# One root for the latents' two layer norms, context halves normalised ahead of the weight split, and the second batch's norms one key sooner: a two-layer Perceiver on eight cores

## The chip, the cores and the metric

The kernel runs as one program on all eight NeuronCores of one Trainium2 chip (trn2; cores 0 to 3 on one die, 4 to 7 on the other). The metric is the device time in microseconds (us) of the slowest core. The kernel before took 784.19 us as the median of three runs (783.63 to 785.77). All rows below come from one profiled execution of it.

## The reference, cut to what matters

Six blocks are added to a stream `x` of 8 batches x 64 latents x 256 channels. Every block reads a layer norm of `x` without gain:

```python
x = x + _L0_xattn_ref(_layernorm(x), ctx_1024, cos, sin, ln_lat_g, ln_lat_b, ln_ctx_g, ln_ctx_b, Wq, Wkv, Wo, bo)
x = x + _L0_attn_ref(_layernorm(x), ...)
x = x + _L0_ffn_ref(_layernorm(x), ...)     # 8 experts
x = x + _L1_xattn_ref(_layernorm(x), ctx_1024, ctx_1024, ...)
x = x + _L1_attn_ref(_layernorm(x), ...)
x = x + _L1_ffn_ref(_layernorm(x), ...)     # 8 experts
```

The change touches only the first block, and there only its start:

```python
lat = layer_norm(latents, ln_lat_g, ln_lat_b)    # latents are themselves _layernorm(x): two norms in a row
ctx = layer_norm(context, ln_ctx_g, ln_ctx_b)    # 8 x 1024 x 256
q = lat @ Wq                                     # 16 heads of 64
k, v = split(ctx @ Wkv);  k = apply_rope(k, cos, sin)
attn = softmax(clip(q @ k.T / 8, -11, 11));  out = (attn @ v) @ Wo + bo
```

Both norms of the latents use eps = 1e-5. With v the variance of a row of `x`, the first norm scales by r1 = (v+eps)^-0.5, its result has the variance v*r1^2, and the second scales by r2 = (v*r1^2+eps)^-0.5.

## The kernel before, in words

Every core computes the first cross-attention whole, for all 8 batches, and after it works on its own latents. `cross_attention_0` holds an instruction list for each engine. Only semaphores tie the engines together, and each engine works through its own list in order, so the order of the work is written out by hand.

The inputs come over SyncE's queue in this order: the columns of small parameters, `x`, two halves of the first context (`raw`, a view of `room`), the query weights `wq` and key weights `wk` (both in the buffer `keys`), the rope tables, `wv`, `wo`. Then follows, for each engine:

- VectorE (DVE): statistics of `x` (L169, L172), the latents' variance (L174), statistics of the first context half (L603); then L707 to L712, which turn the first root into the second and multiply the two; `lat` normalised (L714, four instructions, written into the buffer `mix`); statistics of the second half (L603, L607, L609); then for each of two halves `context_norm` (L614, four tiles) and `split_key_weights` (L699, the low part of half of `wk`). After that it goes through `START`.
- GpSimd (POOL): the roots of the latents (L208, twice) and of the context (L438) as powers of -0.5; the low part of each rounded context half (L461, `z_lo`); then the sum of the two rope products of each key, in `add_key` (L455).
- ScalarE (ACT): `latT` (L492), the rounded key weights (L496, two instructions, which wait for `wk`), the rounded context halves (`round_context`, L509, each waits for `z_normed`); then `START`.
- TensorE (PE): transposes of `lat` (L784), then `START`: queries (L802), transposes of the normalised context (`turn_context`, L795), projected keys (`project_key`, L213 to L215, six 512-column products a half of K), offsets (L777).

`START` is one list of parts that all four engines walk: `q` 0 to 7 are the query projections, `turn` the four pieces of the transposed first context, `key` n the n-th piece of projected keys (eight make the first unit of work), `kbias` and `vbias` offsets, `stats` 0 and 1 and `norm` 0 and 1 the statistics and norms of the second batch's context halves. Each part means something else on each engine. For a key, PE projects it, ACT copies its swapped halves (L523, L524), DVE makes the two rope products (`kcos` L631, `ksin` L633) and POOL adds them (L455). For `q` 7 ACT also loads the table of the exponential (L563). After the list comes the steady loop of 16 units (two a batch) of 8 tiles: score (L825), clip (L642), exponential (L532, L533), split (L650), the next keys, and the weighted sum of the context (`weigh`, L213 to L215 on `p_hi` and `z_hi`). `project_key` n waits until key n-2 has been read by `kcos`, `score` of the first tile waits for all eight keys, and `weigh` of a tile for its split.

After the first cross-attention come self-attention, experts, the second cross-attention, the spiral layer and experts; from there on the weights stream in from memory.

Of the kernel before, what the change touches and what calls it, by code (L numbers as in the profile page):

```python
# [17 lines left out]
P = 128  # L18
B, N, D, S, H = 8, 64, 256, 1024, 16
T = B * N  # L20
TT = T // P
KT = D // P
ST = S // P
EPS = 1e-5
# [14 lines left out]
ALU = mybir.AluOpType  # L39
# [122 lines left out]
        nc.tensor.matmul(bank[:, 0:P], ident[:], ident[:], start=True, stop=True)  # L162


def norm_stats(nc, step, src, work):

    parts, tiles = src.shape[0], work.tiles
    for t in range(tiles):
        last = nc.vector.bn_stats(work.stats[0:parts, t, :], src[:, t, :])  # L169
    step.link(last)  # L170
    for t in range(tiles):
        last = nc.vector.bn_aggr(work.mv[0:parts, t, :], work.stats[0:parts, t, :])  # L172
    step.link(last)
    nc.vector.tensor_scalar(work.var[0:parts, :], work.mv[0:parts, :, 1], EPS, None, ALU.add).then_inc(work.var_ready, 1)  # L174
    work.norms += 1


# [26 lines left out]
def norm_roots(nc, pool, work, half, norms):  # L204

    for n in range(norms):
        pool.wait_ge(work.var_ready, n + 1)
        nc.gpsimd.tensor_tensor(out=work.rstd[:], in0=work.var[:], in1=half[:, 0:work.tiles], op=ALU.pow).then_inc(work.rstd_ready, 1)  # L208
# [53 lines left out]
def cross_attention_0(own, nc, A, sb, sem, c):  # L262


    x, ident, ps = c.x, c.ident, c.ps
# [15 lines left out]
    q = sb("q", [P, NPAIR, B, N], own)  # L281
# [28 lines left out]
    rden_few = sb("rden_few", [P, 4], own)  # L310
    rden_rows = nc.dram_tensor("rden_rows", [UNITS, 8, N], F32, kind="Internal").ap()
    den_rows = nc.dram_tensor("den_rows", [UNITS, 8, N], F32, kind="Internal").ap()
    lat_scale = sb("lat_scale", [P, TT], own)
    lat_work = NormWork(sb, sem, "lat", own, TT)
    ctx_work = NormWork(sb, sem, "ctx", own, ST)

# [42 lines left out]
    def key_ahead(u, t):  # L359
# [5 lines left out]

    START = (("q", 0), ("q", 1), ("turn", (0, 0)), ("kbias", 0), ("q", 2), ("turn", (0, 1)), ("q", 3), ("key", 0), ("turn", (1, 0)), ("key", 1),
             ("key", 2), ("turn", (1, 1)), ("q", 4), ("key", 3), ("kbias", 1), ("key", 4), ("stats", 0), ("q", 5), ("key", 5), ("stats", 1),
             ("q", 6), ("key", 6), ("q", 7), ("key", 7), ("norm", 0), ("vbias", 0), ("key", 8), ("norm", 1), ("key", 9))

    with nc.Block() as block:  # L370
        @block.sync
# [50 lines left out]
        @block.gpsimd  # L422
        def _(pool):
            step = Chain(pool, pool_step)
            step.link(nc.gpsimd.memset(c.half[:], -0.5))
            step.link(nc.gpsimd.memset(ident[:], 0.0))
            step.link(nc.gpsimd.affine_select(out=ident[:], in_=ident[:], compare_op=ALU.not_equal, fill=1.0,
                                              base=0, pattern=[[-1, P]], channel_multiplier=1))
            step.link(nc.gpsimd.memset(ones[:], 1.0))
            pool.sem_inc(consts_made, 1)  # L430
            for i in range(2):
                nc.gpsimd.memset(z_hi[i][:, :, 0:1].bitcast(F32), 1.0)
                nc.gpsimd.memset(z_lo[i][:, :, 0:1].bitcast(F32), 0.0)
            norm_roots(nc, pool, lat_work, c.half, 2)

            def context_root(b):
                pool.wait_ge(ctx_work.var_ready, b + 1)
                nc.gpsimd.tensor_tensor(out=ctx_work.rstd[:], in0=ctx_work.var[:], in1=c.half[:], op=ALU.pow).then_inc(ctx_work.rstd_ready, 1)  # L438

            def queries(u):  # L440

                b, g = u // 2, u % 2
                if u >= 2:
                    pool.wait_ge(score_mm, (u - 1) * ST)
                shape = [P, HALF, 2, N]
                nc.gpsimd.tensor_tensor(out=qblk[u % 2][:], in0=q[:, g * HALF:(g + 1) * HALF, b, :].unsqueeze(2).to_broadcast(shape),
                                        in1=pair_mask[:].unsqueeze(1).unsqueeze(3).to_broadcast(shape), op=ALU.mult).then_inc(qblk_ready, 1)

            def add_key(u, t):
                n = u * ST + t  # L450
                pool.wait_ge(key_sin, n + 1)
                if t % HALF == 0 and u >= 2:

                    pool.wait_ge(score_mm, (u - 2) * ST + HALF * (t // HALF + 1))
                nc.gpsimd.tensor_tensor(out=keys[u % 2][:, t % HALF, (t // HALF) * HS:(t // HALF + 1) * HS],  # L455
                                        in0=kcos[t % 2][:], in1=ksin[t % 2][:], op=ALU.add).then_inc(key_ready, 1)

            context_root(0)
            for hf in range(2):
                pool.wait_ge(z_rounded, hf + 1)  # L460
                nc.gpsimd.tensor_tensor(out=z_lo[0][:, halves(hf), 1:], in0=raw[:, halves(hf), 1:],  # L461
                                        in1=z_hi[0][:, halves(hf), 1:].bitcast(F32), op=ALU.subtract).then_inc(z_split, 1)
            for part, i in START:
                if part == "key":
                    add_key(i // ST, i % ST)
                    if i == HALF:
                        pool.wait_ge(q_act, HALF)
                        queries(0)
                if (part, i) == ("stats", 1):
                    context_root(1)  # L470
            step.link(nc.gpsimd.memset(c.head_mask[:], 1.0))
            for sign, base in ((1, 0), (-1, 15)):
                step.link(nc.gpsimd.affine_select(out=c.head_mask[:], in_=c.head_mask[:], compare_op=ALU.is_ge, fill=0.0,
                                                  base=base, pattern=[[-16 * sign, 8]], channel_multiplier=sign))
            for u in range(UNITS):
                for t in range(ST):
                    if t == 0 and u + 1 < UNITS:
                        queries(u + 1)
                    if u % 2 == 1 and t == 3 and u // 2 + 2 < B:
                        context_root(u // 2 + 2)  # L480
                    if key_ahead(u, t):
                        add_key(*key_ahead(u, t))

        @block.scalar
        def _(act):
# [65 lines left out]
            for part, i in START:  # L551
                if part == "q":
                    act.wait_ge(q_mm, i + 1)
                    nc.scalar.copy(q[:, i].rearrange("p b n -> p (b n)"), q_ps[i % 4]).then_inc(q_act, 1)
                if part == "turn":
                    keep_turned(0, *i)
                if part == "kbias":
                    keep_key_bias(i)
                if (part, i) == ("q", 3):
                    act.wait_ge(rope_loaded, 32)  # L560
                    nc.scalar.activation(sinT[0:64], sinT[0:64], ACT.Copy, scale=-1.0).then_inc(sin_signed, 1)
                if (part, i) == ("q", 7):
                    nc.scalar.activation(one_exp[:], c.half[:, 0:1], ACT.Exp)  # L563
                if part == "key":
                    swap_key(i // ST, i % ST)
                if part == "vbias":
                    act.wait_ge(wvo_loaded, 32)
                    nc.scalar.activation(first_row[:], wv[0:1, 0, :], ACT.Copy, scale=c.col("L0_xattn_ln_ctx_g")[0:1]).then_inc(row_ready, 1)
# [17 lines left out]
        def _(dve):  # L586
# [110 lines left out]
            def split_key_weights(k):  # L697
                dve.wait_ge(wk_rounded, k + 1)
                nc.vector.scalar_tensor_tensor(out=wk_lo[:, k, :], in0=wk[:, k, :], scalar=c.col("L0_xattn_ln_ctx_g", k),  # L699
                                               in1=wk_hi[:, k, :].bitcast(F32), op0=ALU.mult, op1=ALU.subtract).then_inc(wk_split, 1)  # L700

            norm_stats(nc, step, x, lat_work)
            context_stats(0, 0)

            var, rstd = lat_work.var, lat_work.rstd
            dve.wait_ge(lat_work.rstd_ready, 1)
            nc.vector.tensor_copy(lat_scale[:], rstd[:])  # L707
            step.link(nc.vector.tensor_tensor(out=var[:], in0=lat_work.mv[:, :, 1], in1=rstd[:], op=ALU.mult))
            step.link(nc.vector.tensor_tensor(out=var[:], in0=var[:], in1=rstd[:], op=ALU.mult))
            nc.vector.tensor_scalar(var[:], var[:], EPS, None, ALU.add).then_inc(lat_work.var_ready, 1)  # L710
            dve.wait_ge(lat_work.rstd_ready, 2)
            step.link(nc.vector.tensor_tensor(out=lat_scale[:], in0=lat_scale[:], in1=rstd[:], op=ALU.mult))  # L712
            for t in range(TT):
                last = nc.vector.tensor_scalar(lat[:, t, :], x[:, t, :], lat_work.mv[:, t, 0:1], lat_scale[:, t:t + 1], ALU.subtract, ALU.mult)  # L714
            last.then_inc(lat_ready, 1)
            context_stats(0, 1)
            for hf in range(2):
                context_norm(0, halves(hf))
                split_key_weights(hf)
            for part, i in START:  # L720
                if part == "turn":
                    turned_rests(0, *i)
# [1411 lines left out]
```

## Time and profile before

| | |
|---|---|
| median of three runs | 784.19 us |
| the profiled execution, its own time | 785.71 us |
| its span, slowest core (7) | 784.0 us |
| spans of the eight cores | 776.6 to 784.0 us |
| PE / DVE / ACT / POOL busy, share of the span | 94% / 70% / 52% / 29% |
| granted TensorE clock, mean | 0.995 to 0.999 |

How to read it: the span runs from a core's first to its last instruction, each core by its own zero. Busy shares are means over stages with different limits, so a change at the start has to be read in the timeline of the start, and what follows shows whether a shift there is handed on to the end.

### The profile page before, as it was taken

The numbers are of one execution on the slowest core, as the hardware profiler recorded it, in microseconds if no ns is written. First come the engines' busy times: TensorE is split into PE (matmuls) and PEld (weight loads), VectorE is DVE, ScalarE is ACT, GpSimd is POOL, SyncE is SP. The second block draws the span as 40 slices with busy tenths as digits, with TensorE's granted clock in tenths as the row PEclk, the third lists the DMA queues.
The fourth block names the chain that finished last, engine by engine and source line by source line (L and its number), as shares of the span: only waits on it lengthen the run. The fifth ranks groups of instructions, "written<-read, shape, count | busy, mean of one in ns | idle before, by whom it ended". The sixth has DMA issues, their size and how long they took to land. (4 is left out here: it accounts for less than half of the span.)

```text
span 784.0 us, 11974 instructions; the slowest of 8 cores (776.6 to 784.0 us)
## 1 busy us (share of the span) xinstructions
PE 739.4 (94%) x4314; PEld 584.4 (75%) x4314; DVE 549.9 (70%) x1091; ACT 411.3 (52%) x729; POOL 225.1 (29%) x237
## 2 busy tenths in 40 slices
PE   2999999999999999999999999999989899979897
PEld 1567888888888888888888888887775566657844
DVE  5679899899879979969988996765575533324333
ACT  3666667666655875746676675665212322210331
POOL 2453344353334444324334432341042000000000
PEclk9999999999999999999999999999999999999999
DMA  8410100110010020010001001000089986992900
GB/s 251 126 44 1 52 8 3 27 36 8 8 55 8 2 60 8 1 55 9 8 8 55 8 8 55 7 1 8 8 227 311 300 279 227 302 320 75 333 27 4
DMA packets 56202, 65.27 MB, mean 83 GB/s; under 512 B 14968, under 2 KB 48200, under 8 KB 56016
## 3 DMA queue, kind: packets, MB, share of 16 engines
q1 hardware_dynamic: 56144, 64.52, 27.0%
q8 instruction: 34, 0.56, 0.3%
q14 instruction: 24, 0.20, 0.1%
HBM read 64.38 MB, written 0.13 MB: 82 GB/s over the span
## 5 line engine op out<-in xcount | busy, mean ns | idle before, releaser
L455 POOL TENSOR_TENSOR keys<-kcos,ksin 128x512 f32<-128x512 f32 x128 | 167.7, 1310 | 302.0 <-DVE ksin L633 302.0
L532 ACT ACTIVATE p_hi<-clipped 128x512 fp32r<-128x512 f32 x128 | 81.1, 634 | 169.6 <-DVE clipped L642 169.6
L825 PEld LDWEIGHTS ps<-qblk,keys 128*128 128x128 f32 x1024 | 132.9, 191 | 15.6 <-POOL keys L455 2.5
L825 PE MATMUL ps<-qblk,keys 128*128 128x128 f32 x1024 | 136.1, 276 | 1.6 <-POOL keys L455 1.6
L642 DVE TENSOR_SCALAR clipped<-ps 128x512 f32<-128x512 f32 x128 | 87.5, 683 | 48.0 <-PE ps L825 47.1
L213 PE MATMUL ps<-zT_hi,wk_hi 128*128 128x512 f32 x256 | 112.5, 439 | 2.0 <-DVE kcos L631 1.8
L213 PE MATMUL ps<-p_hi,z_hi 128*128 128x512 f32 x256 | 103.0, 402 | 1.6 <-ACT mix L546 1.2
L214 PE MATMUL ps<-p_lo,z_hi 128*128 128x512 f32 x256 | 101.8, 398 | 0.0
L215 PE MATMUL ps<-p_hi,z_lo 128*128 128x512 f32 x256 | 101.6, 397 | 0.0
L631 DVE SCALAR_TENSOR_TENSOR kcos<-ps,kbias,cosT 128x512 f32<-128x512 f32 x128 | 94.8, 740 | 8.8 <-ACT ksin L524 8.8
L215 PE MATMUL ps<-zT_hi,wk_lo 128*128 128x512 f32 x256 | 100.4, 392 | 0.0
L214 PE MATMUL ps<-zT_lo,wk_hi 128*128 128x512 f32 x256 | 100.3, 392 | 0.0
L650 DVE TENSOR_TENSOR p_lo<-ps,p_hi 128x512 fp32r<-128x512 f32 x128 | 87.2, 682 | 13.7 <-ACT ps L533 13.7
L633 DVE SCALAR_TENSOR_TENSOR ksin<-ksin,kbias_swap,sinT 128x512 f32<-128x512 f32 x128 | 95.5, 746 | 0.0
L523 ACT COPY ksin<-ps 64x512 f32<-64x512 f32 x128 | 74.8, 584 | 8.1 <-PE ps L215 3.3
L533 ACT ACTIVATE ps<-clipped 128x512 f32<-128x512 f32 x128 | 74.9, 585 | 0.0
L524 ACT COPY ksin<-ps 64x512 f32<-64x512 f32 x128 | 74.0, 578 | 1.5
L213 PEld LDWEIGHTS ps<-p_hi,z_hi 128*128 128x128 f32 x256 | 48.1, 188 | 15.4 <-issue 4.2
L215 PEld LDWEIGHTS ps<-p_hi,z_lo 128*128 128x128 f32 x256 | 48.2, 188 | 11.8
L213 PEld LDWEIGHTS ps<-zT_hi,wk_hi 128*128 128x128 f32 x256 | 48.5, 190 | 10.5 <-DVE kcos L631 3.2
L215 PEld LDWEIGHTS ps<-zT_hi,wk_lo 128*128 128x128 f32 x256 | 48.0, 188 | 10.7
L214 PEld LDWEIGHTS ps<-p_lo,z_hi 128*128 128x128 f32 x256 | 48.1, 188 | 10.3
(335 smaller groups left out, 935.6 us busy)
## 6 DMA issues: line engine op xcount, KB each, us to landing
room<-in_ctx SPq DMA_DIRECT2D x11, 1024.0 KB, 6.8
x_rawT<-in_ctx_T SPq DMA_DIRECT2D x8, 1024.0 KB, 11.4
up_a<-in_L_ffn_w SPq DMA_DIRECT2D x8, 512.0 KB, 10.3
down_a<-in_L_ffn_w SPq DMA_DIRECT2D x8, 512.0 KB, 11.4
x_raw<-in_ctx SPq DMA_DIRECT2D x4, 1024.0 KB, 12.4
up_a<-in_L_ffn_W SPq DMA_DIRECT2D x3, 1024.0 KB, 12.1
down_a<-in_L_ffn_W SPq DMA_DIRECT2D x3, 1024.0 KB, 10.9
up_c<-in_L_ffn_W SPq DMA_DIRECT2D x3, 1024.0 KB, 14.9
```

The costliest lines, as they stand in the source:

```text
L213: nc.tensor.matmul(out, w[0], m[0], start=start, stop=False)
L214: nc.tensor.matmul(out, w[0], m[1], start=False, stop=False)
L215: return nc.tensor.matmul(out, w[1], m[0], start=False, stop=stop)
L455: nc.gpsimd.tensor_tensor(out=keys[u % 2][:, t % HALF, (t // HALF) * HS:(t // HALF + 1) * HS], in0=kcos[t % 2][:], in1=ksin[t % 2][:], op= ...
L523: nc.scalar.copy(ksin[t % 2][0:64], keys_ps[t % 2][64:128])
L532: nc.scalar.activation(p_hi[n % NH][:], clipped[n % 2][:], ACT.Exp, scale=DH ** -0.5)
L533: nc.scalar.activation(score_ps[t % 2], clipped[n % 2][:], ACT.Exp, scale=DH ** -0.5).then_inc(exp_done, 1)
L631: nc.vector.scalar_tensor_tensor(out=kcos[t % 2][:], in0=keys_ps[t % 2], scalar=kbias[:, pair:pair + 1], in1=cosT[:, at], op0=ALU.add, op1 ...
L633: nc.vector.scalar_tensor_tensor(out=ksin[t % 2][:], in0=ksin[t % 2][:], scalar=kbias_swap[:, pair:pair + 1], in1=sinT[:, at], op0=ALU.add ...
L642: nc.vector.tensor_scalar(clipped[n % 2][:], score_ps[t % 2], top, -top, ALU.min, ALU.max).then_inc(clip_done, 1)
L650: nc.vector.tensor_tensor(out=p_lo[n % NH][:], in0=score_ps[t % 2], in1=p_hi[n % NH][:].bitcast(F32), op=ALU.subtract).then_inc(p_split, 1)
L825: last = nc.tensor.matmul(score_ps[t % 2][:, j * P:(j + 1) * P], keys[u % 2][:, j, t * P:(t + 1) * P], qblk[u % 2][:, j].rearrange("p a n ...
```

## The change

- `norm_stats` gets an argument `twice`. With it the variance is turned into v*(1+eps)+eps^2, whose power -0.5 is r1*r2, so one root takes the place of two. L707 to L712 and the buffer `lat_scale` go, `norm_apply` writes `lat`.
- DVE normalises both context halves, then splits the two halves of the key weights; before, norm and split took turns.
- POOL waits for both normalised halves (`z_normed`, 2) ahead of its first `z_lo`.
- In `START` the second batch's norms move one key ahead: `norm` 0 from behind `key` 7 to ahead of it, `norm` 1 from behind `key` 8 to ahead of it and of `vbias`. ACT's first exponential with its table load moves from behind the copy of `q` 7 to behind that of `q` 6.

```diff
-def norm_stats(nc, step, src, work):
+def norm_stats(nc, step, src, work, twice=False):
...
+    if twice:
+        nc.vector.tensor_scalar(work.var[0:parts, :], work.mv[0:parts, :, 1], 1.0 + EPS, EPS * EPS, ALU.mult, ALU.add).then_inc(work.var_ready, 1)
+    else:
+        nc.vector.tensor_scalar(work.var[0:parts, :], work.mv[0:parts, :, 1], EPS, None, ALU.add).then_inc(work.var_ready, 1)
...
-             ("q", 6), ("key", 6), ("q", 7), ("key", 7), ("norm", 0), ("vbias", 0), ("key", 8), ("norm", 1), ("key", 9))
+             ("q", 6), ("key", 6), ("q", 7), ("norm", 0), ("key", 7), ("norm", 1), ("vbias", 0), ("key", 8), ("key", 9))
...
-            norm_roots(nc, pool, lat_work, c.half, 2)
+            norm_roots(nc, pool, lat_work, c.half, 1)
...
             context_root(0)
+            pool.wait_ge(z_normed, 2)
             for hf in range(2):
...
-                if (part, i) == ("q", 7):
+                if (part, i) == ("q", 6):
                     nc.scalar.activation(one_exp[:], c.half[:, 0:1], ACT.Exp)
...
-            norm_stats(nc, step, x, lat_work)
+            norm_stats(nc, step, x, lat_work, twice=True)
             context_stats(0, 0)
-
-            var, rstd = lat_work.var, lat_work.rstd
-            dve.wait_ge(lat_work.rstd_ready, 1)
-            nc.vector.tensor_copy(lat_scale[:], rstd[:])
-            step.link(nc.vector.tensor_tensor(out=var[:], in0=lat_work.mv[:, :, 1], in1=rstd[:], op=ALU.mult))
-            step.link(nc.vector.tensor_tensor(out=var[:], in0=var[:], in1=rstd[:], op=ALU.mult))
-            nc.vector.tensor_scalar(var[:], var[:], EPS, None, ALU.add).then_inc(lat_work.var_ready, 1)
-            dve.wait_ge(lat_work.rstd_ready, 2)
-            step.link(nc.vector.tensor_tensor(out=lat_scale[:], in0=lat_scale[:], in1=rstd[:], op=ALU.mult))
-            for t in range(TT):
-                last = nc.vector.tensor_scalar(lat[:, t, :], x[:, t, :], lat_work.mv[:, t, 0:1], lat_scale[:, t:t + 1], ALU.subtract, ALU.mult)
-            last.then_inc(lat_ready, 1)
+            norm_apply(nc, dve, lat, x, lat_work).then_inc(lat_ready, 1)
             context_stats(0, 1)
             for hf in range(2):
                 context_norm(0, halves(hf))
-                split_key_weights(hf)
+            for k in range(KT):
+                split_key_weights(k)
```

## Rows read from the trace of the kernel before

**Rows 1.** Spans and granted clock of the cores: cores 6 and 7.

```profile
core 6: 777.4 us, clock 0.997
core 7: 784.0 us, clock 0.995
```

**Rows 2.** Busy time by stage, core 7: stretch, its length, PE, PEld, DVE, ACT, POOL, clock, DMA, GB/s.

```profile
64.00:128.00 64.00, 63.72 (x342) 52.74 (x343) 58.91 (x104) 43.57 (x77) 25.15 (x20) 1.00 0.07 20
```

**Rows 3.** Timeline, DVE, core 7, start: start us, us, line, out<-in, count [idle before <-releaser].

```profile
11.13 0.15 DVE L707 COPY lat_scale<-lat_rstd 128x4 f32<-128x4 f32 x1
...
13.08 1.38 DVE L714 TENSOR_SCALAR mix<-x,lat_mv,lat_scale 128x256 f32<-128x256 f32 x4
...
18.41 1.38 DVE L614 TENSOR_SCALAR room<-room,ctx_mv,ctx_rstd 128x256 f32<-128x256 f32 x4 [1.75 <-POOL ctx_rstd L438]
...
20.90 3.41 DVE L614 TENSOR_SCALAR room<-room,ctx_mv,ctx_rstd 128x256 f32<-128x256 f32 x4
```

**Rows 4.** Timeline, POOL, core 7: the first low part, and the second batch's root.

```profile
21.15 2.35 POOL L461 TENSOR_TENSOR z_lo<-room,z_hi 128x1020 fp32r<-128x1020 f32 x1 [2.78 <-ACT z_hi L509]
...
49.61 1.65 POOL L438 TENSOR_TENSOR ctx_rstd<-ctx_var,half 128x8 f32<-128x8 f32 x1 [0.90 <-DVE ctx_var L609]
```

**Rows 5.** Timeline, ACT, core 7, start, and the table load.

```profile
17.95 2.19 ACT L496 ACTIVATE wk_hi<-keys,cols 128x1024 fp32r<-128x1024 f32 x2 [0.59 <-DMA keys<-in_wk_pairs]
20.05 1.03 ACT L509 CAST z_hi<-room 128x1020 fp32r<-128x1020 f32 x1
24.34 1.04 ACT L509 CAST z_hi<-room 128x1020 fp32r<-128x1020 f32 x1 [3.26 <-DVE room L614]
25.29 1.07 ACT L554 COPY q<-ps 128x512 f32<-128x512 f32 x2
...
50.15 1.28 ACT L563 ACT_TABLE_LOAD   x1
```

**Rows 6.** Timeline, PE, core 7, start.

```profile
17.41 5.99 PE L802 MATMUL ps<-mix,keys 128*128 128x512 f32 x8 [0.87 <-ACT mix L492]
...
24.80 1.99 PE L802 MATMUL ps<-mix,keys 128*128 128x512 f32 x4
27.71 0.63 PE L795 MATMUL ps<-ident,room 128*128 128x128 f32 x4 [0.93 <-DVE zT_lo L666]
```

**Rows 7.** DMA issues, core 7: KB each, median us from issue (2.80) to landing.

```profile
keys<-in_wq_pairs SPq DMA_DIRECT2D x1, 1024.0 KB, 11.7
```

**Rows 8.** Timeline, DVE, core 7, end of the list and first tile.

```profile
52.86 0.75 DVE L631 SCALAR_TENSOR_TENSOR kcos<-ps,kbias,cosT 128x512 f32<-128x512 f32 x1 [2.01 <-ACT ksin L524]
...
54.19 2.36 DVE L614 TENSOR_SCALAR room<-room,ctx_mv,ctx_rstd 128x256 f32<-128x256 f32 x4
...
61.39 0.68 DVE L642 TENSOR_SCALAR clipped<-ps 128x512 f32<-128x512 f32 x1
63.26 0.69 DVE L650 TENSOR_TENSOR p_lo<-ps,p_hi 128x512 fp32r<-128x512 f32 x1 [1.19 <-ACT ps L533]
```

**Rows 9.** Timeline, PE, core 7, first scores, key 11 and first weighted sum.

```profile
55.80 1.16 PE L825 MATMUL ps<-qblk,keys 128*128 128x128 f32 x8 [0.49 <-POOL keys L455]
...
60.87 0.53 PE L213 MATMUL ps<-zT_hi,wk_hi 128*128 128x512 f32 x1 [1.04 <-DVE kcos L631]
...
64.00 0.51 PE L213 MATMUL ps<-p_hi,z_hi 128*128 128x512 f32 x1 [0.42 <-DVE p_lo L650]
```

**Rows 10.** Timeline, core 6: the second rounded half on ACT.

```profile
23.53 1.04 ACT L509 CAST z_hi<-room 128x1020 fp32r<-128x1020 f32 x1 [2.73 <-DVE room L614]
```

**Rows 11.** Timeline, core 6: first instruction of self-attention on DVE.

```profile
568.86 1.41 DVE L169 BATCH_NORM_STATS2 sa_stats<-x 128x6 f32<-128x256 f32 x4 [0.33 <-PEq L370]
```

**Rows 12.** Timeline, core 7: the same instruction.

```profile
569.69 1.41 DVE L169 BATCH_NORM_STATS2 sa_stats<-x 128x6 f32<-128x256 f32 x4 [0.33 <-PEq L370]
```

**Rows 13.** Timeline, PE, core 2: its first query projections.

```profile
17.55 5.15 PE L802 MATMUL ps<-mix,keys 128*128 128x512 f32 x8 [0.87 <-ACT mix L492]
```

**Rows 14.** Timeline, PE, core 4: the same.

```profile
17.22 6.42 PE L802 MATMUL ps<-mix,keys 128*128 128x512 f32 x8 [0.87 <-ACT mix L492]
```

More of the change, by code:

```diff
@@ L173, in norm_stats @@
     step.link(last)
-    nc.vector.tensor_scalar(work.var[0:parts, :], work.mv[0:parts, :, 1], EPS, None, ALU.add).then_inc(work.var_ready, 1)
+    if twice:
+        nc.vector.tensor_scalar(work.var[0:parts, :], work.mv[0:parts, :, 1], 1.0 + EPS, EPS * EPS, ALU.mult, ALU.add).then_inc(work.var_ready, 1)
+    else:
+        nc.vector.tensor_scalar(work.var[0:parts, :], work.mv[0:parts, :, 1], EPS, None, ALU.add).then_inc(work.var_ready, 1)
     work.norms += 1
@@ L312, in cross_attention_0 @@
     den_rows = nc.dram_tensor("den_rows", [UNITS, 8, N], F32, kind="Internal").ap()
-    lat_scale = sb("lat_scale", [P, TT], own)
     lat_work = NormWork(sb, sem, "lat", own, TT)
```

## The prediction, made before the changed kernel was run

> **What bounds the kernel now.** I read the spans of the cores first, then busy time by stage, then the timelines of the start, engine by engine. Core 7 is the slowest, 784.0 us [rows 1], so the sum is made on it. From 64 us on TensorE is busy 63.72 of 64 us [rows 2]: it never waits, and the work there is not touched. So the change can act only ahead of 64 us, and what it saves there is a shift of all that follows. That such a shift is handed on can be read by setting two cores side by side: core 7 rounds its second context half 0.81 us behind core 6 (24.34 against 23.53), and begins self-attention 0.83 us behind it (569.69 against 568.86) [rows 5, 10 to 12]. Some 545 us of attention neither absorb nor stretch a lag. The weights of the later stages are asked for only from there on, so they shift too.
>
> At the start the reader should follow one chain backwards. TensorE's second transpose of the context, at 27.71, waits for VectorE's low part [rows 6], that for ScalarE's copy of the first transpose, and ScalarE does that copy behind its second `z_hi`. That one begins at 24.34 and had waited 3.26 us for the second normalised half [rows 5]. VectorE finished that half at 24.31, because its four norms took 3.41 us instead of 1.38, beside POOL's `z_lo` of 2.35 us [rows 3, 4], and because a weight split stands ahead of them.
>
> **Part 1, one root.** The five small operations and the second root go, so L714 begins where L707 begins now: 11.13 instead of 13.08, 1.95 us sooner [rows 3]. The changed variance instruction has the same form and costs nothing more. What VectorE does next moves with it: the first context norm begins at 18.41 - 1.95 = 16.46. The first queries would begin at 17.41 - 1.95 = 15.46; their weights have landed by 2.80 + 11.7 = 14.5 [rows 6, 7], so they don't hold them.
>
> **Part 2, both halves before the weight split.** Eight norms in a row, undisturbed: 16.46 to about 19.1 (two times 1.38, less the overlap). But the rounded halves don't follow at once: ScalarE is behind the landing of `wk` at 17.95, then its two roundings of `wk`, and reaches the first `z_hi` at 20.05 as before [rows 5]. The second follows 0.95 us later, the spacing of such an instruction and the next (24.34 to 25.29 [rows 5]): 21.00 instead of 24.34. That is 3.34 us, and of these Part 2 alone would bring nearly all (with the norms from 18.41 the second half is ready at 21.05), while Part 1 alone would still meet POOL's `z_lo` from 21.15 on and bring some 0.4. The two overlap, they don't add.
>
> The splits move to about 19.1 to 21.6, each held by its half of the rounded `wk` at most; the first key needs them only at 26.5. POOL's new wait (`z_normed`, 2) costs nothing: `z_lo` waits for the rounded half until 21.1 anyway, two us behind the last norm. Behind it on POOL stand only the two `z_lo` and the first key sum, due at 31. Does TensorE keep up? Its third query projection begins at 24.80 - 1.95 = 22.85 and leaves it free some 1.6 us later, 24.5; the second transpose could begin at 27.71 - 3.34 = 24.37. That is level. How long the first queries take depends on the clock: eight instructions took 5.15 us on core 2 and 6.42 on core 4, 5.99 here [rows 6, 13, 14], so up to 0.4 more or 0.8 less. I take 3.3 for parts 1 and 2, bounds 2.8 and 3.6 (the other slow core, 2, would save 3.58 by the same sum, core 6, 2.81).
>
> **Part 3, the list.** I use the times of before; all of it shifts by 3.3. VectorE idles 2.01 us ahead of key 7 at 52.86, since ScalarE loads a table at 50.15 [rows 5, 8]. Now the load stands behind `q` 6, ahead of key 6's swap: that ends at about 49.7, so key 6's products begin at 49.8 instead of 49.44, and end at 51.2. POOL's root ends at 49.61 + 1.65 = 51.26 [rows 4], and POOL goes on with key 6's sum at once, 1.3 us. So `norm` 0 begins behind or beside it and ends at 53.7 to 53.9 (2.36 beside such a sum [rows 8], or all of the sum and then 1.38). I take 53.9. Key 7's products begin at 53.8, 0.94 later than now, and end at 55.2; `norm` 1 beside POOL's sum takes 2.36 again; keys 8 and 9 follow without a pause, and the first clip comes at 60.05 instead of 61.39, 1.34 sooner. TensorE sees both signs. The first scores wait for key 7's sum: 56.7 instead of 55.80, and key 10 is 0.9 late too. Key 11 has waited 1.04 for `kcos`; now `kcos` is 1.3 sooner and the work ahead of it 0.9 later, so it begins at 60.46 instead of 60.87, behind TensorE's own work; with its six products and the value offsets (64.00 - 0.42 - 60.87 = 2.7) TensorE is free at 63.1. The split that the first weighted sum waits for is done at 60.05 + (63.26 - 61.39) + 0.69 = 62.6. So that sum begins at 63.1 instead of 64.00 [rows 8, 9]: 0.9 us sooner. Bounds: 0.4 (the first `norm` costs half a us more) and 1.3 (TensorE's queue hides no more than VectorE gains). DMA issues are not moved; the second context's load follows the transposes and shifts with them.
>
> For the norm beside a sum the row says 2.36 us [rows 8]. The Trainium skill (SBUF — State Buffer, "Who interferes with whom") says that the pair of ports which the two engines share is an exclusive lock, held for a whole instruction by whoever issues first. By that `norm` 0 waits out the whole sum and the gain of this part is 0.9; by the row it would be 1.1. The 3.41 us of the norms beside `z_lo` agrees with it.
>
> **The sum.** 3.3 + 0.9 = 4.2 us. The profiled execution took 785.71 (its span 784.0 and 1.71 around it), so it would be 781.5. That execution is 1.5 above the median; the median of before, 784.19, gives 780.0.
>
> **Rivals.**
>
> A: the slowest core gains more, because lags inside a pair of cores shrink. Core 7's lag on core 6 is 0.83 us at self-attention but 6.6 at the end [rows 1, 11, 12]: it grows eightfold where weights stream in. Its source is the arrival of `x`; afterwards the bound is the arrival of `wk`, and the lag would be 0.81 - (3.34 - 2.81) = 0.28. If the end follows in proportion, the pair ends 2.3 apart about a mean of (777.4 + 784.0)/2 - 4.0 = 776.7, core 7 at 777.9, 6.1 sooner: median 778.1. Against it: the same core may be served later for a reason that stays, and each core's zero is its own.
>
> B: TensorE's clock does not rise sooner. On eight cores it rose while the first queries ran (5.15 to 6.42 us for them [rows 13, 14]), with no fixed distance from their start. If it rises at the same time as now, the first queries, 1.95 sooner, run at the low level (1.2 GHz) almost throughout, TensorE comes free for the second transpose 0.9 late and the copy behind it 0.5 more: 4.2 - 1.4 = 2.8, median 781.4. The Trainium skill (TensorE: Matmul & The Clock Gate, "Part 1: The HAM clock gate") says that the window by which activity is judged runs freely, whatever the kernel does. By that rule the moment is a matter of luck on each core, B holds for some cores and not for others, and only the slowest one's luck shows in the time.
>
> C: the list moves work the wrong way. If scores and keys set the pace and not VectorE's backlog, the 0.9 us that key 7 loses stays lost: 3.3 - 0.9 = 2.4, median 781.8. Against it stands that TensorE waits for `kcos` and for the split ahead of 64 us [rows 9], both of which come sooner.
>
> D, slower than before: the weight-streaming stages from self-attention on take longer once the cores arrive closer together and ask for their weights at once. They take 784.0 - 569.7 = 214.3 us on core 7 and 208.5 on core 6 [rows 1, 11, 12]. The change is a loss from the point where core 7 takes over 218.5; if the spread seen between the two, some 6.6, came on top, it would end 6.6 - 4.2 = 2.4 above, median 786.6. Nothing in the profile shows such a loss beyond the slower of a pair.
>
> **How the numbers follow.** Forecast 780.0, chance 0.54; A 0.20; B 0.12; C 0.10; D 0.04. About 0.3%, 2.35 us, is what a measurement of this kernel tells from no change. Faster by more needs less than 781.8: the forecast, A, two thirds of B and four tenths of C, 0.86. Within: the rest of B and C, 0.10. Slower: 0.04. The range reaches below A's time by the runs' own half us or so and above to C's and its bound: 777.4 to 782.1; outside lie D and tails of A and C.
>
> **What would show it.** L714 at about 11.1; four and four norms of 1.38 us from 16.5; the second `z_hi` at 21.0, right behind the first; the second transpose at 24.4 to 24.8; key 7's `kcos` at 53.8 - 3.3 = 50.5; first clip at 56.7; first weighted sum at 59.8; self-attention at 565.5 on core 7, and 0.3 rather than 0.83 earlier on core 6. A shows in the spread of the spans, B in first queries that last over 6.4 us, C in a weighted sum that begins after 61. The forecast is wrong if `wk` lands later than 17.95, or if a shift of 4.2 at self-attention is no longer there at the end.

## The result and the profile after

The changed kernel takes 781.96 us (median of six runs, 780.74 to 782.37) against 785.53 us of the kernel before, measured beside it (783.63 to 787.11): a ratio of 0.9952 with the 95% interval 0.9937 to 0.9966, or 3.8 us less (2.7 to 4.9); the two medians lie 3.6 apart. Forecast were 4.2 us less and 780.0 us. The six runs of before include the three that the forecast started from, and their median lies 1.3 us above that of the three. So 781.96 is only 0.14 us inside the upper end of the range, 782.1. The chip also has a second, slower state in some executions, whatever the kernel; all ratios here leave those out, the means of spans below leave out every execution with a core's granted clock under 0.985, and where too few executions are left, the traces alone are read, up to the start of self-attention.

Three moments are read from each core's timeline in every run: T, the start of the second context transpose; W, the start of the first weighted sum; S, the first statistics of self-attention. Means over the eight cores of one profiled execution each, the last row a second one of the changed kernel, taken with the experiments:

| | T | W - T | S - T | S |
|---|---|---|---|---|
| kernel before | 27.28 | 36.31 | 542.00 | 569.28 |
| changed kernel | 24.37 | 35.33 | 541.04 | 565.41 |
| difference | -2.91 | -0.98 | -0.96 | -3.87 |
| changed kernel, second trace | 24.88 | 35.34 | 541.04 | 565.92 |

So the two parts of the change stand side by side in the trace: 2.9 us ahead of the second transpose and 0.98 in the list, and what is gained by W is there at S. The two traces of the changed kernel agree in W - T and S - T to 0.01 us, but their T differs by 0.5: it depends on when the weights and `x` land and on how long the first queries take. By the second trace the gain ahead of T is 2.4. From S to the end the mean over the cores is 210.4 us before and 210.9 in both traces of the changed kernel. The mean of the eight spans, over many executions, is 780.5 us before (18 executions) and 776.7 changed (7), 3.8 less.

The cores of the changed kernel, core 4 now the slowest [before: rows 1]:

```profile
core 4: 779.0 us, clock 0.996
core 5: 774.7 us, clock 0.997
...
core 6: 778.3 us, clock 0.995
core 7: 773.9 us, clock 0.995
```

The stage from 64 us on, core 4, with the columns of [rows 2]: TensorE is as busy as before.

```profile
64.00:128.00 64.00, 63.72 (x344) 52.67 (x343) 58.66 (x104) 43.74 (x77) 24.62 (x19) 1.00 0.08 20
```

VectorE's timeline, core 4, where [rows 3] and [rows 8] were (start, us, line, out<-in, count [idle before <-releaser]):

```profile
11.01 1.36 DVE L187 TENSOR_SCALAR mix<-x,lat_mv,lat_rstd 128x256 f32<-128x256 f32 x4
...
16.34 2.67 DVE L618 TENSOR_SCALAR room<-room,ctx_mv,ctx_rstd 128x256 f32<-128x256 f32 x8 [1.76 <-POOL ctx_rstd L441]
18.92 2.48 DVE L703 SCALAR_TENSOR_TENSOR wk_lo<-keys,cols,wk_hi 128x1024 fp32r<-128x1024 f32 x2
...
46.10 0.75 DVE L635 SCALAR_TENSOR_TENSOR kcos<-ps,kbias,cosT 128x512 f32<-128x512 f32 x1 [0.23 <-ACT ksin L528]
...
47.64 2.38 DVE L618 TENSOR_SCALAR room<-room,ctx_mv,ctx_rstd 128x256 f32<-128x256 f32 x4
49.94 0.74 DVE L635 SCALAR_TENSOR_TENSOR kcos<-ps,kbias,cosT 128x512 f32<-128x512 f32 x1
...
55.52 1.36 DVE L637 SCALAR_TENSOR_TENSOR ksin<-ksin,kbias_swap,sinT 128x512 f32<-128x512 f32 x1
56.80 0.68 DVE L646 TENSOR_SCALAR clipped<-ps 128x512 f32<-128x512 f32 x1
58.66 0.69 DVE L654 TENSOR_TENSOR p_lo<-ps,p_hi 128x512 fp32r<-128x512 f32 x1 [1.19 <-ACT ps L537]
```

The latents are normalised at 11.01, all eight context norms take 2.67 us together where the second four alone took 3.41, and the pause of 2.01 us ahead of key 7 is down to 0.23 ahead of key 6. One row is new, on all eight cores: a rope product of 1.36 us instead of 0.74, beside POOL's key sum.

POOL, core 4 [rows 4]:

```profile
20.95 4.98 POOL L465 TENSOR_TENSOR z_lo<-room,z_hi 128x1020 fp32r<-128x1020 f32 x2 [4.64 <-ACT z_hi L513]
...
45.95 1.65 POOL L441 TENSOR_TENSOR ctx_rstd<-ctx_var,half 128x8 f32<-128x8 f32 x1 [0.90 <-DVE ctx_var L613]
47.60 1.30 POOL L458 TENSOR_TENSOR keys<-kcos,ksin 128x512 f32<-128x512 f32 x1
...
55.02 1.31 POOL L458 TENSOR_TENSOR keys<-kcos,ksin 128x512 f32<-128x512 f32 x1 [2.20 <-DVE ksin L637]
```

ScalarE, core 4 [rows 5]: the two roundings of the context run back to back behind those of the key weights, and the query copies follow at 21.65 instead of 25.29.

```profile
17.68 2.19 ACT L500 ACTIVATE wk_hi<-keys,cols 128x1024 fp32r<-128x1024 f32 x2 [2.40 <-DMA keys<-in_wk_pairs]
19.77 1.97 ACT L513 CAST z_hi<-room 128x1020 fp32r<-128x1020 f32 x2
21.65 1.06 ACT L558 COPY q<-ps 128x512 f32<-128x512 f32 x2
```

TensorE, core 4 [rows 6, 9]: the second transpose begins at 24.07 and the weighted sum at 59.41, and the idle times of 0.93 and 0.42 us that stood ahead of them are down to some 0.1.

```profile
15.34 5.38 PE L796 MATMUL ps<-mix,keys 128*128 128x512 f32 x8 [0.87 <-ACT mix L496]
...
22.11 1.98 PE L796 MATMUL ps<-mix,keys 128*128 128x512 f32 x4
24.07 0.63 PE L789 MATMUL ps<-ident,room 128*128 128x128 f32 x4
...
52.87 1.16 PE L819 MATMUL ps<-qblk,keys 128*128 128x128 f32 x8 [0.49 <-POOL keys L458]
...
59.41 0.50 PE L217 MATMUL ps<-p_hi,z_hi 128*128 128x512 f32 x1
```

### The profile page after: what moved, and what is told of

It reads as the page before. It is cut to its first block and busy times, and to the rows that moved or that the text cites. A ratio compares the mean times of both kernels' runs of the same rounds, so it can differ in the third digit from the quotient of the medians.

```text
span 779.0 us, 11969 instructions; the slowest of 8 cores (773.3 to 779.0 us)
## 1 busy us (share of the span) xinstructions
PE 736.9 (95%) x4314; PEld 583.3 (75%) x4314; DVE 548.1 (70%) x1086; ACT 411.2 (53%) x729; POOL 224.3 (29%) x236
```

## The experiments

Two chains lead to T, each with a fixed length: from the start of ScalarE's roundings of the key weights (`wk`, when they have landed) along ScalarE, VectorE, TensorE; and from the start of the first queries (Q) along TensorE's own queue, with the queries' own length (the span of the eight instructions). In the changed kernel T is the later of wk + 6.39 and Q + length + 3.22. Core 4: 17.68 + 6.39 = 24.07 against 15.34 + 5.38 + 3.22 = 23.94, measured 24.07. On six of the eight cores the second is later; on core 3 it gives 15.37 + 6.58 + 3.22 = 25.17, measured 25.18. In the kernel before T is, within 0.03, the later of wk + 9.20 and Q + 10.30: there the second chain runs over VectorE's work behind the latents and does not contain the queries' length.

**Part 1 alone.** One root (L707 to L714 go as in the change), all else as before.

```diff
-            norm_stats(nc, step, x, lat_work)
+            norm_stats(nc, step, x, lat_work, twice=True)
...
+            norm_apply(nc, dve, lat, x, lat_work).then_inc(lat_ready, 1)
```

> The kernel before with part 1 alone: one root for the latents, everything else as before. The queries begin 1.9 us sooner on each core. Theory of the prediction: the second context transpose still waits behind the four norms that lie beside POOL's first low part, so it moves by 0.4 us at most and the time by about 0.4 (ratio 0.9995). Rival: the root is what held the start; then the transpose moves by 1.9 and the ratio is 0.9975. Distance from the second transpose to the first weighted sum stays 36.3.

Only one execution is left for the time (784.61 us), too few for a ratio; its trace decides. ScalarE and TensorE of core 0:

```profile
18.05 2.19 ACT L500 ACTIVATE wk_hi<-keys,cols 128x1024 fp32r<-128x1024 f32 x2 [2.11 <-DMA keys<-in_wk_pairs]
20.15 1.02 ACT L513 CAST z_hi<-room 128x1020 fp32r<-128x1020 f32 x1
23.88 1.04 ACT L513 CAST z_hi<-room 128x1020 fp32r<-128x1020 f32 x1 [2.71 <-DVE room L618]
```

```profile
15.99 6.77 PE L796 MATMUL ps<-mix,keys 128*128 128x512 f32 x8 [0.87 <-ACT mix L496]
...
27.25 0.63 PE L789 MATMUL ps<-ident,room 128*128 128x128 f32 x4 [1.11 <-DVE zT_lo L670]
```

T is wk + 9.20 on all eight cores; before it was 9.19 to 10.11, in the mean 9.45. So the root alone saves 0.25 in the mean, as expected (0.4 at most), and nothing on cores where `x` lands early: it only takes the second of the two bounds away. ScalarE still waits for the second half, 2.71 us.

**Part 2 alone.**

```diff
+            pool.wait_ge(z_normed, 2)
...
             for hf in range(2):
                 context_norm(0, halves(hf))
-                split_key_weights(hf)
+            for k in range(KT):
+                split_key_weights(k)
```

> The kernel before with part 2 alone: both halves normalised ahead of the weight split, POOL waiting for both. The second rounded half follows the first at once, 3.3 us sooner on core 7. Theory of the prediction: this alone brings nearly all of the 3.3, second transpose 27.3 to about 24.3 in the mean of the cores, ratio 0.996. Rival: TensorE's own queue is next; its first queries still begin at 16.2 to 17.5, it comes free for the second transpose only at about 26, so 1.3 us are gained, ratio 0.9983, and parts 1 and 2 are worth more together than one by one.

Ratio 0.9979 (0.9961 to 0.9997), 1.6 us. T - wk is 7.82 in the mean, 1.63 less than before. Core 2, TensorE, is the best of them:

```profile
16.36 5.14 PE L804 MATMUL ps<-mix,keys 128*128 128x512 f32 x8 [0.87 <-ACT mix L493]
21.34 0.60 PE L797 MATMUL ps<-ident,room 128*128 128x128 f32 x4
```

Its roundings run back to back (1.97 us), as the prediction had it, but T, 24.72, is 16.36 + 5.14 + 3.22: TensorE's queue, and so it is on all eight cores, within 0.02. The rival of the expectation holds. The parts together lower T - wk from 9.45 to 6.67, by 2.78 (to 6.92, by 2.53, in the second trace), where one by one they bring 0.25 and 1.63: the root pays only once the halves are early, since it moves the other bound.

**Part 3 alone.**

```diff
-             ("q", 6), ("key", 6), ("q", 7), ("key", 7), ("norm", 0), ("vbias", 0), ("key", 8), ("norm", 1), ("key", 9))
+             ("q", 6), ("key", 6), ("q", 7), ("norm", 0), ("key", 7), ("norm", 1), ("vbias", 0), ("key", 8), ("key", 9))
...
-                if (part, i) == ("q", 7):
+                if (part, i) == ("q", 6):
```

> The kernel before with part 3 alone: second batch's norms one key sooner and the exponential's table load behind query 6. Theory: distance from the second transpose to the first weighted sum 35.3 instead of 36.3 us, second transpose unmoved, ratio 0.9988. Rival (C of the prediction): the late key 7 stays late, distance 37.2, ratio above 1.

Ratio 0.9988 (0.9955 to 1.0022), which the time cannot tell from no change; the trace can. TensorE, core 3:

```profile
27.73 0.63 PE L795 MATMUL ps<-ident,room 128*128 128x128 f32 x4 [0.85 <-DVE zT_lo L666]
...
63.10 0.50 PE L213 MATMUL ps<-p_hi,z_hi 128*128 128x512 f32 x1
```

W - T is 35.37 here and 35.32 to 35.39 on all cores, 0.95 less than before. The mean of the eight spans is 779.4 us (6 executions) against 780.4 (9) beside it, so the gain reaches the end too. Rival C falls.

**POOL's wait alone,** to price what the norms and POOL do to each other.

```diff
             context_root(0)
+            pool.wait_ge(z_normed, 2)
```

> The kernel before with only POOL's wait added: the first low part starts after both halves are normalised, norm and split still take turns. Theory: the four second norms take 1.38 instead of 3.41 us, since nothing of POOL runs beside them, and end 2.0 us sooner; the second transpose moves by the same 1.3 as with part 2 alone if TensorE's queue is next, by 2.0 if it is not. Rival: the 3.41 us come from something else (ScalarE's reads), and stay.

Ratio 0.9975 (0.9931 to 1.0019). VectorE and POOL of core 5:

```profile
21.34 1.38 DVE L615 TENSOR_SCALAR room<-room,ctx_mv,ctx_rstd 128x256 f32<-128x256 f32 x4
```

```profile
22.80 5.64 POOL L462 TENSOR_TENSOR z_lo<-room,z_hi 128x1020 fp32r<-128x1020 f32 x2 [3.99 <-DVE room L615]
```

The four norms are back at 1.38 us. So the 3.41 us of [rows 3] were POOL's `z_lo`, 2.03 of them; and on this core POOL's two operations took 5.64 us for two of 2.35 with a weight split beside them. T - wk is 8.58 in the mean, 0.87 less, where the expectation had 1.3. T is Q + length + 3.22 on all eight cores again, and in this trace the queries began 0.3 later and took 0.4 longer than in the one of part 2 alone (17.11 and 6.16 against 16.84 and 5.76), which is the difference.

**The list, taken apart:** the table load back behind query 7, and the norms back behind keys 7 and 8, each in the changed kernel.

```diff
-                if (part, i) == ("q", 6):
+                if (part, i) == ("q", 7):
```

> The changed kernel with ScalarE's table load back behind query 7; the norms stay one key sooner. Theory: the load hides beside the first moved norm, which runs on VectorE while ScalarE loads, so the distance from the second context transpose to the first weighted sum stays at the changed kernel's 35.3 us. Rival: the load is what gave the gain; the distance goes back towards 36.3.

W - T stays between 35.28 and 35.34 on all cores: the load hides beside the moved norm.

```diff
-             ("q", 6), ("key", 6), ("q", 7), ("norm", 0), ("key", 7), ("norm", 1), ("vbias", 0), ("key", 8), ("key", 9))
+             ("q", 6), ("key", 6), ("q", 7), ("key", 7), ("norm", 0), ("vbias", 0), ("key", 8), ("norm", 1), ("key", 9))
```

> The changed kernel with the second batch's norms back behind keys 7 and 8, the table load staying behind query 6. Theory: key 7's swap now ends 0.7 us sooner, VectorE's idle time shrinks by that, distance 35.6 us, 0.7 short of before's 36.3 against 0.95 for the change. Rival: only the norms' place counts; distance 36.3.

VectorE, core 4:

```profile
48.97 0.75 DVE L635 SCALAR_TENSOR_TENSOR kcos<-ps,kbias,cosT 128x512 f32<-128x512 f32 x1 [0.93 <-ACT ksin L528]
50.30 2.37 DVE L618 TENSOR_SCALAR room<-room,ctx_mv,ctx_rstd 128x256 f32<-128x256 f32 x4
```

W - T is 35.50 to 35.65, mean 35.55, close to the 35.6 expected. Against the 36.31 of the kernel before, the moved norms alone bring 1.0 and the moved load alone 0.8, since both fill the same pause; the load adds nothing once the norms are moved.

**TensorE's clock, first attempt.** The changed kernel with 56 more products while TensorE waits for the latents.

```diff
+            keep_clock(nc, ps[:, 2, :], ident, 56)
             pe.wait_ge(lat_ready, 1)
```

> The changed kernel with 56 more products of 128 columns on TensorE (into an unused bank) while it waits for the latents, so that its clock is at the upper level when the queries start. Tests rival B and TensorE's queue. Theory: the eight first query instructions take about 3.9 instead of 5.4 to 6.6 us, and the second transpose begins 6.4 us behind the landing of the key weights on every core (changed kernel: 6.39 to 7.09, mean 6.67), 0.3 sooner in the mean. Rival: the clock has no part in the spread; the mean stays at 6.7. If the products run into the queries, it begins later.

Each product is two rows of the trace. 56 were too many. TensorE, core 6:

```profile
2.06 15.01 PE L162 MATMUL ps<-ident 128*128 128x128 f32 x112 [2.06 <-POOLq L433]
...
19.04 3.70 PE L797 MATMUL ps<-mix,keys 128*128 128x512 f32 x8 [1.10 <-ACT mix L496]
```

They ran to 17.07, into the latents' work, and T is later. What it shows is the length of the queries at the upper level of the clock, 3.70 us on all eight cores, against 5.1 to 6.8 in the runs without these products.

**The roundings of the context out of the path.**

```diff
-            for hf in range(2):
-                round_context(0, hf)
             for part, i in START:
...
+                if (part, i) in (("kbias", 0), ("turn", (0, 1))):
+                    round_context(0, 0 if part == "kbias" else 1)
```

> The changed kernel with ScalarE's two roundings of the first context (z_hi) moved out of the path: the first behind the key offsets, the second behind the second transposed copy; nothing before the first weighted sum reads them except POOL's low parts. Theory: ScalarE reaches the first transposed copy 1.4 us sooner, and then TensorE's queue is the bound: second transpose 0.3 sooner in the mean, distance from the landing of the key weights 6.4 instead of 6.67. Rival: ScalarE's roundings alone set the path; 1.9 sooner, distance 4.8.

TensorE, core 0:

```profile
15.05 5.57 PE L796 MATMUL ps<-mix,keys 128*128 128x512 f32 x8 [1.63 <-DMA keys<-in_wq_pairs]
20.46 0.60 PE L789 MATMUL ps<-ident,room 128*128 128x128 f32 x4
...
22.02 1.98 PE L796 MATMUL ps<-mix,keys 128*128 128x512 f32 x4
23.84 0.60 PE L789 MATMUL ps<-ident,room 128*128 128x128 f32 x4
```

T is Q + length + 3.22 on all eight cores (here 15.05 + 5.57 + 3.22 = 23.84), and T - wk is 6.98 in the mean, no better than the 6.67 of the changed kernel: the queries of this run were long, 5.57 to 6.52. TensorE's queue is the bound behind the one that the change removed. With nothing to wait for, the second transpose follows the third query projection by 1.82 us (22.02 to 23.84).

**The changed kernel again, beside the last three.** No edit.

> The changed kernel once more, for its time beside the next three on the same chip, and for the law read so far: the second context transpose begins at the later of (landing of the key weights + 6.39) and (start of the first queries + their length + 3.22). Expected: ratio 0.995 to the kernel before; which core of a pair is the slower one at the end changes from run to run (against rival A, which ties it to the lag at the start).

Ratio 0.9945 (0.991 to 0.9979). T is within 0.05 of the later of the two sums on all cores. S of the pairs (0,1), (2,3), (4,5), (6,7) lies 0.81, 1.69, 0.94 and 0.53 apart, and their spans end 3.6, 3.9, 3.0 and 4.7 apart, in the last pair the other way round than at S. Over many executions the two cores of a pair end some 4.4 us apart in the mean, in the changed kernel (7 executions) as in the kernel before (18).

**32 products ahead of the latents.** As the first attempt, with 32 in place of 56.

> The changed kernel with 32 more products of 128 columns on TensorE ahead of the latents' transposes (they end by about 11 us). Theory: first eight query instructions 3.7 us on every core, TensorE's queue no longer the bound, second transpose 6.39 behind the landing of the key weights everywhere: 0.3 us sooner in the mean than the changed kernel, 0.7 on its latest core; time 0.3 to 0.7 less. Rival: the clock at the start makes no difference to the second transpose.

Ratio 0.9958 (0.9925 to 0.9991), so no gain in time; the mean of the eight spans is 777.3 us (6 executions) against 776.7. The queries take 3.67 to 3.70 on six cores and 5.37 on the other two, where the granted clock from 16 to 19 us is 0.50 and 0.52, and T is wk + 6.38 to 6.40 on all eight, as expected. But on cores 1, 2 and 4 W - T is 36.8 to 37.1 instead of 35.3. TensorE, core 1, and its stages (columns as in [rows 2]):

```profile
14.69 3.67 PE L797 MATMUL ps<-mix,keys 128*128 128x512 f32 x8 [1.85 <-DMA keys<-in_wq_pairs]
...
24.44 1.09 PE L790 MATMUL ps<-ident,room 128*128 128x128 f32 x4 [2.71 <-DVE zT_lo L670]
25.32 3.09 PE L797 MATMUL ps<-mix,keys 128*128 128x512 f32 x4
```

```profile
22.00:25.00 3.00, 0.56 (x3) 0.59 (x4) 0.69 (x1) 2.54 (x8) 3.00 (x2) 0.89 0.93 298
25.00:28.00 3.00, 3.00 (x8) 1.52 (x6) 0.69 (x1) 0.59 (x1) 1.22 (x1) 0.54 0.58 148
```

The queries end sooner, the transpose does not begin sooner, and the 2.71 us between are idle. Behind that pause the granted clock is 0.54, mostly the lower level of 1.2 GHz, a query projection takes 3.09 instead of 1.88, and 1.6 us are lost. The three cores that lost had paused 2.62 to 2.77 us, the others 0.35 to 2.06.

**Both together,** products and late roundings.

> The 32 products and the late roundings of the first context together. Theory: both bounds move, TensorE's to start of queries + 6.9 (about 22.2) and ScalarE's to about 22.1, so the second transpose begins 2.1 us sooner than in the changed kernel (22.2 instead of 24.4) although the late roundings alone brought nothing; time 779.8 less by about 2 on the scale of the first runs, ratio 0.9925. Rival: another wait stands at 24; 0.3 as with the products alone.

TensorE, core 7:

```profile
2.06 9.82 PE L162 MATMUL ps<-ident 128*128 128x128 f32 x64 [2.06 <-POOLq L433]
12.45 1.09 PE L779 MATMUL ps<-ident,mix 128*128 128x128 f32 x8 [0.57 <-DVE mix L187]
15.35 3.67 PE L797 MATMUL ps<-mix,keys 128*128 128x512 f32 x8 [1.80 <-DMA keys<-in_wq_pairs]
...
22.82 0.63 PE L790 MATMUL ps<-ident,room 128*128 128x128 f32 x4 [0.42 <-DVE zT_lo L670]
```

T is 22.85 in the mean, 1.5 and 2.0 sooner than in the two traces of the changed kernel: 4.5 to 4.6 behind `wk` on the six cores with short queries, and set by TensorE's queue on the two whose queries took 5.35 and 5.37. T - wk is 4.79 in the mean, against 6.67 and 6.92 in the changed kernel, 6.39 with the products alone and 6.98 with the late roundings alone. The pause on core 7 is 0.42, the longest of the eight 1.15, and W - T stays at 35.35 to 35.55. S is 564.04 against 565.41 and 565.92; either edit alone left it at 565.6 or later. The measured ratio is 0.9950 (0.9915 to 0.9985), no better than the 0.9945 of the changed kernel, but that interval is 5 us wide. The mean of the eight spans is 775.5 us (5 executions) against the 776.7 of the changed kernel: 1.3 us less, some 0.5 either way, so most of what is gained at S is still there at the end.

**And the second batch's second norm out of the list.**

```diff
-             ("q", 6), ("key", 6), ("q", 7), ("norm", 0), ("key", 7), ("norm", 1), ("vbias", 0), ("key", 8), ("key", 9))
+             ("q", 6), ("key", 6), ("q", 7), ("norm", 0), ("key", 7), ("vbias", 0), ("key", 8), ("key", 9))
...
                     split(u, t)
+                    if (u, t) == (0, 1):
+                        context_norm(1, halves(1))
```

> As the one before, and the second batch's second norm (four tiles) leaves the list and runs on VectorE behind the first loop's second split. Theory: keys 8 and 9 are 2.3 us sooner, the first weighted sum is then bound by TensorE's own work and begins 34.7 instead of 35.3 us behind the second transpose; VectorE is some 1.8 us ahead of TensorE there and hides the norm, so self-attention is 0.6 us sooner too. Rival: the norm, 1.4 to 2.4 us, makes VectorE late in the first unit and the 0.6 is given back.

VectorE, core 5:

```profile
54.83 0.69 DVE L646 TENSOR_SCALAR clipped<-ps 128x512 f32<-128x512 f32 x1
56.70 0.69 DVE L654 TENSOR_TENSOR p_lo<-ps,p_hi 128x512 fp32r<-128x512 f32 x1 [1.19 <-ACT ps L537]
...
59.83 2.00 DVE L618 TENSOR_SCALAR room<-room,ctx_mv,ctx_rstd 128x256 f32<-128x256 f32 x4
```

W - T is 34.46 to 34.67, and S - T 540.1 to 540.4 instead of 541.0: 0.8 less than in the changed kernel in the mean, so nothing is given back. S is 563.65 in the mean, 1.8 and 2.3 sooner than in the changed kernel, although the queries took 5.32 to 5.37 on six cores here (granted clock 0.50 to 0.58 from 17 to 19 us) and T is 23.43. So 32 products do not keep the clock up on every core, and what decides it was not tried. The ratio is 0.9894 (0.9838 to 0.9951), the best of all kernels here, from two executions only; its interval overlaps that of the changed kernel.

## Why the prediction was right, and where it was off

The sign, the place and nearly the sum were right: 3.8 us measured against 4.2, with the gain in the start and in the list where the forecast had it. That the time itself, 781.96, fell inside the range was close and owes something to luck: the range ended 0.14 above it, and was built on a median of before that three more runs raised by 1.3.

- **That a shift is handed on:** shown. S - T is the same on all cores to 0.12 in either kernel; 3.87 us at S (3.36 by the second trace), 3.8 in the time and 3.8 in the mean of the spans.
- **Part 1:** the norm of the latents at 11.01, forecast 11.1. "Part 1 alone some 0.4" was 0.25 in the mean.
- **Part 2:** the roundings back to back, as forecast; on core 4, T at 24.07 with `wk` 0.27 sooner than on core 7 before, which makes the 24.4 of the forecast.
- **"Part 2 alone would bring nearly all" failed.** It brought 1.63 us of 2.5 to 2.8. The step compared the second rounding of each case and stopped there; it did not ask when TensorE would be free if the queries stayed where they were. On core 2 that is 16.36 + 5.14 + 3.22 = 24.72. The two parts do not overlap as the prediction said; together they bring more than their sum.
- **"That is level":** it was, on core 4. On six of eight cores TensorE's queue was later, by up to 0.7 us, since the queries' length is 5.4 to 6.6. The step also took the time from the third query projection to the free engine as "some 1.6 us"; it is 1.82 with nothing to wait for. 22.85 + 1.82 = 24.67 would have made TensorE's queue the bound on core 7, with 3.0 us saved and not 3.3. The forecast's own sum (the second `z_hi` right behind the first) gives 2.8 to 3.6 by core, 3.0 in the mean; the mean measured is 2.9. The latest core at S moved from 569.85 to 566.29, 3.56. So the 3.3, taken from the slowest core of one execution, was the term that came out too large: core 7 there had `x` late, and which core has that changes from run to run.
- **Part 3:** forecast 0.9, measured 0.98, and 0.95 alone. VectorE's own gain was forecast as 1.34 and was 4.43 - 3.44 = 0.99 on core 4 (first clip 61.23 to 56.80, T 27.51 to 24.07): the rope product of 1.36 us was not in the sum. It hardly shows in W, since the split (58.66 + 0.69 = 59.35) was ready when TensorE's own work was (58.19 + 1.10 = 59.29). `norm` 0 beside the sum took 2.38: the row's 2.36 was the right price, and the 2.69 that the prediction took by the whole sum was 0.3 too long. One of the four norms took 1.41 us and the others 0.40, so one seems to have slipped in ahead of the sum.
- **Rival A** is refuted as put. Lags at S of 0.17 (cores 4 and 5) and 0.02 (cores 0 and 1 with both edits) still end 4.3 and 2.8 apart, and one pair changes its order. The slowest core did end 5.0 sooner in the profiled execution (784.0 to 779.0), where pairs end 2.3 to 4.7 apart instead of 3.6 to 6.6, but that is one draw: over many executions the mean distance is some 4.4 in both kernels. Why a pair spreads where weights stream in was not tried and stays open.
- **Rival B** holds in part: the queries' length is a matter of each core's luck, 5.38 to 6.58 in this run, and costs 0.1 to 0.7 at T where the prediction had 1.4 for the worst. The Trainium skill's freely running window (TensorE: Matmul & The Clock Gate, "Part 1: The HAM clock gate") agrees: in the ten executions without added products the queries start at 14.6 to 17.9 and their lengths lie between 5.05 and 6.77 us, in no order.
- **Rivals C and D:** C is refuted by the list alone. Of D nothing clear was seen: the 0.5 us more between S and the end lie within what other traces of both kernels and their variants show there (210.4 to 211.9).
- **POOL's new wait** cost nothing, and in the kernel before it was worth 0.87 at T by itself.

## What to carry to other kernels

A move is worth what the next bound allows: for each candidate write down not only when the released operand is ready but when the consuming engine's own queue reaches it, with the untouched work ahead in it. Two edits that each do next to nothing can be worth 1.5 to 2 us together, as the late roundings and the early products were at T, and one of them alone can cost on some cores, as the products did where TensorE then waited 2.6 us or more. Where the end-to-end time has an interval of 2 us or more, the distance between two landmarks ahead of the noisy stage decides such questions to 0.1 us. A landmark by itself, such as T, still carries the luck of its own execution, 0.5 us here, and the mean of all cores' spans over several executions says more than the slowest core's time.

## What the runs showed of the hardware

- Pauses of 2.62 to 2.77 us on TensorE were followed on three of eight cores by the lower level of the clock and a loss of some 1.6 us; the pauses of 0.35 to 2.06 on the other five cost nothing. A pause of 3.30 on core 7 with the root alone cost nothing either, so the length of the pause does not settle it.
- VectorE's rope product with both inputs in SBUF took 1.36 us instead of 0.74 when it began 0.5 us into one of POOL's sums of 1.31, ending with or behind it, and POOL's two low parts took 4.98 us instead of 4.7 (twice 2.35) when a weight split with two SBUF inputs had begun before them. The Trainium skill (SBUF — State Buffer, "Who interferes with whom") says that such an instruction contends with one of POOL that reads SBUF; the two rows agree. The same product took 0.77 where only the last 0.2 us of a sum lay beside it (core 0 of the changed kernel: from 32.59, beside a sum from 31.50 to 32.82).
- Eight query instructions take 3.67 to 3.70 us at the upper level of the clock and 5.05 to 6.77 when it rises while they run. On core 4 of the changed kernel their weight loads start 0.85 us apart up to 18.06 and 0.43 apart from 18.84 on. The column of the granted clock reads 1.00 there all along; on core 3 with the 32 products the same spacing of 0.85 stands beside a granted clock of 0.50 (16 to 19 us). So at the start of a trace that column does not show every stretch at the lower level, and the spacing does.
